# A spare landing buffer for the last input tile of the next batch, in an eight-core macaron layer

### What is the reference?

```python
def ffn(x, weight):
    return jnp.einsum('bsi,oi->bso', x, jnp.sign(weight))

def attn(h, W_basis, W_v, b_v, W_o, b_o):      # B,T,C = 32,2048,1024; R = 64; 16 heads
    latent = h @ W_basis.T                     # queries and keys alike, shared by the heads
    v = (h @ W_v.T + b_v).reshape(B, T, nh, hd).transpose(0, 2, 1, 3)
    scores = einsum('bqr,bkr->bqk', latent, latent) / sqrt(R)
    att = softmax(where(causal, scores, -inf))
    y = einsum('bqk,bhkd->bhqd', att, v)
    return y.transpose(0, 2, 1, 3).reshape(B, T, C) @ W_o.T + b_o

x = x + 0.5 * ffn(layernorm(x), ffn_weight)
x = x + attn(layernorm(x), ...)
x = x + 0.5 * ffn(layernorm(x), ffn_weight)
```

### What was edited?

A buffer `xsp` of the size of one tile is added. Tile 15 of the next batch entry is loaded into `xsp`; that load waits for the load of tile 11 and for the finish of the current entry's last four tiles, and no longer for the store of tile 15. GpSimd copies `xsp` to `x_sb` once the store and the load have ended. The statistics of tile 15 read `xsp`, and the finish of the last four tiles waits for the copy too.

```diff
+        xsp = _st.enter_context(nc.sbuf_tensor("xsp", [128, C], F32))
...
-        def emit_stat_tile(po, ti, gates):
+        def emit_stat_tile(po, ti, gates, src=None):
+            sv = src if src is not None else x_sb[:, ti * C:(ti + 1) * C]
...
             def emit_nx_stats(ti):
                 sevs = nx_stats.setdefault(ti // 4, [])
-                sevs += emit_stat_tile(po_nx, ti, [xin_tile[ti]])
+                sevs += emit_stat_tile(
+                    po_nx, ti, [xin_tile[ti]],
+                    src=(xsp[:, :] if ti == NT - 1 else None))
+                if ti == NT - 1:
+                    sevs.append(xsp_cp[0])
                 if ti % 4 == 3:
                     carry_finish_ffn1[ti // 4] = emit_finish(
                         po_nx, ti // 4, sevs)
...
                 if b + 1 < NB:
-                    xin_tile[ti] = S.op(
-                        "gpsimd",
-                        lambda e, b=b, g=g, t=t, ti=ti: e.dma_start(
-                            x_sb[:, ti * C:(ti + 1) * C],
-                            x_hbm[(b + 1) * 4 + g, :, t, :]),
-                        waits=[ev_xout[(b, ti)],
-                               xin_tile.get(ti - 4, carry_xin.get(ti + 12))],
-                        inc=f"dXI{ti % 4}", amt=16)
+                    if ti == NT - 1:
+                        xin_tile[ti] = S.op(
+                            "gpsimd",
+                            lambda e, b=b: e.dma_start(
+                                xsp[:, :], x_hbm[(b + 1) * 4 + 3, :, 3, :]),
+                            waits=[xin_tile.get(ti - 4,
+                                                carry_xin.get(ti + 12)),
+                                   finish_ffn1[3]],
+                            inc=f"dXI{ti % 4}", amt=16)
+                        xsp_cp[0] = S.op(
+                            "gpsimd",
+                            lambda e, ti=ti: e.tensor_copy(
+                                x_sb[:, ti * C:(ti + 1) * C], xsp[:, :]),
+                            waits=[ev_xout[(b, ti)], xin_tile[ti]], inc="G")
+                    else:
...
```

More of the change, by code:

```diff
@@ L241, in build_program @@
         tr_ev = [None, None]
-        def emit_stat_tile(po, ti, gates):
+        def emit_stat_tile(po, ti, gates, src=None):
+            sv = src if src is not None else x_sb[:, ti * C:(ti + 1) * C]
             evsum = S.op("vector",
-                         lambda e, po=po, ti=ti: e.reduce_sum(
-                             sums[:, po + ti:po + ti + 1],
-                             x_sb[:, ti * C:(ti + 1) * C], axis=AX.X),
+                         lambda e, po=po, ti=ti, sv=sv: e.reduce_sum(
+                             sums[:, po + ti:po + ti + 1], sv, axis=AX.X),
                          waits=gates, inc="V")
             evsq = S.op("scalar",
-                        lambda e, ti=ti: e.activation(
-                            dump[:, :], x_sb[:, ti * C:(ti + 1) * C], AF.Square),
+                        lambda e, ti=ti, sv=sv: e.activation(
+                            dump[:, :], sv, AF.Square),
                         waits=list(gates) + [evsq_rd_done[0]], inc="S")
@@ L848, in build_program @@
             nx_stats = {}
+            xsp_cp = [None]
             def emit_nx_stats(ti):
                 sevs = nx_stats.setdefault(ti // 4, [])
-                sevs += emit_stat_tile(po_nx, ti, [xin_tile[ti]])
+                sevs += emit_stat_tile(
[3 more added lines that the diff above has]
+                    sevs.append(xsp_cp[0])
                 if ti % 4 == 3:
@@ L866, in store_hook @@
                 if b + 1 < NB:
-                    xin_tile[ti] = S.op(
-                        "gpsimd",
-                        lambda e, b=b, g=g, t=t, ti=ti: e.dma_start(
-                            x_sb[:, ti * C:(ti + 1) * C],
-                            x_hbm[(b + 1) * 4 + g, :, t, :]),
-                        waits=[ev_xout[(b, ti)],
-                               xin_tile.get(ti - 4, carry_xin.get(ti + 12))],
-                        inc=f"dXI{ti % 4}", amt=16)
+                    if ti == NT - 1:
[13 more added lines that the diff above has]
+                    else:
+                        xin_tile[ti] = S.op(
+                            "gpsimd",
+                            lambda e, b=b, g=g, t=t, ti=ti: e.dma_start(
+                                x_sb[:, ti * C:(ti + 1) * C],
+                                x_hbm[(b + 1) * 4 + g, :, t, :]),
+                            waits=[ev_xout[(b, ti)],
+                                   xin_tile.get(ti - 4,
+                                                carry_xin.get(ti + 12))],
+                            inc=f"dXI{ti % 4}", amt=16)
                     if ti >= 1:
```

### What does the profiler show before the change?

The page is one execution under the profiler, slowest core; times in us unless marked ns, Lnnn a source line. Parts: engine busy times, 40 slices in busy tenths (PEclk is TensorE's granted clock), DMA queues, the critical chain, the costliest instruction groups (busy, mean ns, idle before and its releaser), DMA issues.

```text
span 4180.4 us, 53935 instructions; the slowest of 8 cores (4161.8 to 4180.4 us)
## 1 busy us (share of the span) xinstructions
PE 3661.5 (88%) x19856; PEld 1930.7 (46%) x19856; DVE 1720.3 (41%) x3039; ACT 815.4 (20%) x1306; POOL 234.8 (6%) x264
## 2 busy tenths in 40 slices
PE   2899788988899978889889998888898998898889
PEld 1445344544455534445444544444454454444444
DVE  5742233334673233333566223333366522333333
ACT  3321111111221111111222111112122211111111
POOL 1000000000100000000100000000010000100000
PEclk9999899999999989999999999999999998999999
DMA  4221334543200133445320122345431012245521
GB/s 140 93 79 41 116 111 136 182 161 132 106 1 31 41 128 117 151 154 187 126 76 1 41 81 101 121 150 188 166 117 45 11 41 106 83 139 166 176 97 71
DMA packets 113165, 440.10 MB, mean 105 GB/s; under 512 B 13552, under 2 KB 13552, under 8 KB 110864
## 3 DMA queue, kind: packets, MB, share of 16 engines
q1 hardware_dynamic: 85136, 335.84, 24.3%
q0 software_dynamic: 18560, 67.26, 4.5%
q10 hardware_dynamic: 9216, 33.56, 2.0%
HBM read 361.11 MB, written 75.50 MB: 104 GB/s over the span
## 4 chain that ended last, share of the span: by engine, by line
PE 78%; DVE 10%; ACT 4%; DMA 4%; issue 3%; DVEq 0%; ACTq 0%; POOLq 0%; SPq 0%
PE psB L397 10%; PE psC L397 10%; PE psB L764 8%; PE psB L543 8%; PE psC L764 8%; PE psC L543 8%; PE psD L817 7%; PE psD L820 6%; PE psD L331 4%; PE psE L686 3%; PE psF L514 2%; DMA vr<-v_scr 2%; DVE yfml L754 2%; DVE y L730 2%; PE psD L740 2%
## 5 line engine op out<-in xcount | busy, mean ns | idle before, releaser
L695 ACT ACTIVATE e_sb<-psE,cbias 128x128 f32<-128x128 f32 x544 | 200.0, 368 | 1401.6 <-PE psE L686 1401.4
L817 PE MATMUL psD<-vr,ehb 128*128 128x512 bf16 x1088 | 429.5, 395 | 28.3 <-DMA vr<-v_scr 10.4
L764 PE MATMUL psB<-warena,yfml 128*128 128x512 bf16 x1536 | 348.0, 384 | 90.4 <-DVE yfml L754 90.4
L820 PE MATMUL psD<-vr,ehb 128*128 128x512 bf16 x1088 | 425.1, 391 | 0.0
L331 PE MATMUL psD<-ident_sb,xh 128*128 128x128 f32 x1536 | 224.8, 297 | 196.5 <-DVE xh L317 170.2
L791 POOL TENSOR_TENSOR x_sb<-x_sb,tmpo 128x512 f32<-128x512 f32 x128 | 162.5, 1270 | 3402.7 <-DVE tmpo L779 3402.7
L764 PE MATMUL psC<-warena,yfml 128*128 128x512 bf16 x1536 | 342.0, 379 | 0.0
L250 ACT ACTIVATE dump<-x_sb 128x1024 f32<-128x1024 f32 x192 | 202.8, 1056 | 685.9 <-DVE x_sb L409 357.3
L708 DVE CAST ehb<-e_sb 128x128 bf16<-128x128 f32 x544 | 126.1, 232 | 468.6 <-ACT e_sb L695 461.7
L331 PEld LDWEIGHTS psD<-ident_sb,xh 128*128 128x128 f32 x1536 | 200.8, 155 | 238.8 <-issue 209.8
L543 PE MATMUL psB<-warena,xhi 128*128 128x512 bf16 x1024 | 305.4, 380 | 0.0
(11 more groups left out here) (111 smaller groups left out, 4625.5 us busy)
## 6 DMA issues: line engine op xcount, KB each, us to landing
vr<-v_scr SPq DMA_DIRECT2D x544, 512.0 KB, 4.5
x_sb<-x_in POOLq DMA_DIRECT2D x64, 512.0 KB, 3.9
v_scr<-vwl ACTq DMA_DIRECT2D x64, 512.0 KB, 2.6
y_out<-x_sb POOLq DMA_DIRECT2D x64, 512.0 KB, 2.9
warena<-wol_scr SPq DMA_DIRECT2D x8, 2048.0 KB, 13.0
warena<-wvl_scr SPq DMA_DIRECT2D x6, 2048.0 KB, 10.5
tmpo<-wo_t SPq DMA_DIRECT2D x8, 512.0 KB, 3.5
wol_scr<-warena SPq DMA_DIRECT2D x1, 4096.0 KB, 15.2
```

Of the source, the lines that this page charges most:

```text
L695: lambda e, esl=esl, es=es: e.activation(e_sb[:, es:es + 128], psE[:, esl:esl + 128], AF.Exp, bias=cbias[:, 0:1], scale=0.125),
L764: last = e.matmul(ps[:, 0:512], yfml[:, aoff + cc * 128: aoff + (cc + 1) * 128], warena[:, woff + cc * C + h * 512: woff + cc * C + (h + 1 ...
L817: e.matmul(pd[:, 0:512], ab[:, es:es + 128], vr[:, base + voff:base + voff + 512], start=(st and j == 0), stop=(sp and j == 2))
L820: e.matmul(pd[:, 512:1024], ab[:, es:es + 128], vr[:, base + voff + 512:base + voff + 1024], start=(st and j == 0), stop=(sp and j == 2))
```

### How fast was the old version?

| what | value |
|---|---|
| timed, median of 2 runs | 4500.01 us (4356.31 and 4643.70) |
| the profiled execution's own time | 4182.31 us |
| its span on the slowest core | 4180.4 us |
| PE busy | 3661.5 us, 88% of the span |
| DVE busy | 1720.3 us, 41% |
| ACT busy | 815.4 us, 20% |
| POOL busy | 234.8 us, 6% |
| HBM traffic | 361.11 MB read, 75.50 MB written, 104 GB/s over the span |
| chain that ended last | PE 78%, DVE 10%, ACT 4%, DMA 4%, issue 3% |

### Faster or slower?

Change in run time: -0.13%.

The changed kernel takes 0.9987 of the time of the kernel before, 95% interval 0.998 to 0.9993: of the 4188.29 us before that is 5.4 us less, by the interval 2.9 to 8.4 us. The medians of all executions are 4188.29 us before (41 runs) and 4183.53 us after (44 runs); single executions of either kernel lie up to some 610 us above that when one half of the chip runs at a lower TensorE clock, the ratio leaves those out, and the two early times of before (4356 and 4644 us) are by their size of that kind.

A forecast was written before the change was run, and what follows sets the result against it. TensorE was taken to bound the kernel, at 88% of the span. Three changes of batch at 3.2 us each gave 9.6 us (0.2%), so from 4500 us the forecast was 4490 us, range 4170 to 4640 us.

The forecast's parts named there:

- the three gaps: At the three changes of batch TensorE stands still 14.44 us; forecast to shrink 3.2 us each, 9.6 us in all.
- The step that failed: Tile 15's load, issued right behind its store at about 1115.4 us, was to land near 1119.2 us.
- the 3.3 us reckoned with: Store time and waiting ahead of tile 15's load, forecast to leave the chain at each change of batch.
- the strongest way to the other side: Overlapping load and store, or copy and reductions, slow each other; copy ends 4 us later, gaps grow 1 us, about 4503 us.
- The copy: GpSimd's added copy of 1024 columns, estimated at 1.3 to 2.5 us beside the reductions, ending near 1120.5 to 1121.8 us.
- The statistics of tile 14: VectorE's reductions of tile 14, two times about 1.22 us, were to end just as tile 15 lands near 1119.2 us.

### Why was the prediction wrong in its size?

What was right. The change was forecast to shorten the three gaps in which TensorE stands still at a change of batch, and only those, and it does shorten them: mean gap 14.16 us before, 12.24 us after. The place, the sign and the smallness (within 2%) hold.

The step that failed. It was said that the load of tile 15, once issued right behind the store of tile 15 instead of after it, would still take its 3.76 us and land at 1119.2 us, so that each gap would lose 3.2 us and the kernel 9.6 us. The kernel lost 5.4 us (2.9 to 8.4). (1119.2 us is a time in the trace of the slowest core, where TensorE stopped at 1113.4 us.) Over all cores and changes of batch the issue did come 3.0 us earlier, (8.90 - 3.83) - (6.98 - 4.92), near the 3.3 us reckoned with; the load then took 4.92 us instead of 3.83 us and gave 1.1 us of it back. **The main cause of what was measured: the change takes the wait for the store out of the chain, and the load, which now moves together with that store, gives back 1.1 of the 3.0 us.** With the store of tile 15 left out at the changes of batch, the load took 3.98 us and the gap fell from 12.24 to 10.70 us; 0.6 us of that is the load's earlier issue, the rest the shorter load. With the load issued by ScalarE, on another queue and 0.5 us ahead of the store, the store took 5.36 us instead of 3.12 us and the load 4.79 us in the mean, though in 14 of the 24 gaps only 3.7 to 4.3 us: two transfers at once cost each other time on different queues too, and what the load saves by going first the store pays. How much of the load's 1.1 us comes from standing behind the store was not separated. That they contend for the DMA engines fits the trace of the kernel before, where the store alone kept the 16 engines 0.91 busy in its fullest microsecond; whether the memory behind them has a part was not tried.

In terms of the forecast, the 9.6 us and the 5.0 us found in the gaps differ by 3 x 1.1 us for the longer load, 3 x 0.2 us for an issue that came 3.0 us earlier where the sum went by 3.2 us, and 3 x 0.25 us lost after the gap (below). The forecast named this overlap, but only as the strongest way to the other side, and left it out of the sum; the 3.76 us that it used had been measured on a load beside which no store of its core was moving. The Trainium skill, in "DMA: Bandwidth & Descriptors", section "Issuing engines are not separate DMA queues", says that transfers started by the scalar, sync or gpsimd engine run on the same 16 DMA engines and interleave. The run with the load on ScalarE's queue agrees: 5.36 us for the store beside the load of the other queue, against 2.94 us in the kernel before.

The copy. GpSimd's copy from the spare buffer was estimated at 1.3 to 2.5 us, beside the reductions; it takes 1.04 us, ends about 1.3 us before the second reduction of tile 15 in all 24 gaps and slows neither. It cost nothing.

The statistics of tile 14. They were held to end just as tile 15 lands, by the first change of batch of one core. In the changed kernel they end before it lands: VectorE waits 2.28 us for the load in the mean (1.81 us at the first change of batch on the slowest core). With the load of tile 15 issued ahead of the store of tile 13 this wait was gone, and the gap was 9.83 us.

A small loss after the gap. From the end of the gap to the second group of matmuls (into `psC`) of the next batch entry it takes 9.59 us before and 9.84 us after, so of the 1.92 us of gap 1.67 us arrive. Why these 0.25 us are lost was not tried. In both kernels the granted clock falls to half, the lower of its two levels, during the gap (0.50 from its seventh microsecond on) and is back at full (1.00) within 25 us of TensorE's stop on core 4 at the first change of batch.

The time forecast, 4490 us, was taken off 4500 us, the median of the two early times, and lies 306 us above the 4184 us measured; only the difference can be compared. The range, 4170 to 4640 us, was set by the same two times and was far wider than the matter needed: the executions that the ratio compares lie within 4174 to 4192 us.

### What carries over to other kernels?

A transfer that is moved up so that it overlaps with another does not keep the duration that it had alone: take the pair's time from first issue to last landing, here 5.5 to 5.9 us for a store of 2.9 us and a load of 3.8 us, and not the sum of waits removed. If a buffer of its own makes a load independent of a store, issue it so early that nothing waits for it, here two tiles ahead, and not right behind the last store: the load still took 4.7 us, beside another store, but the gap was 9.8 us that way and 12.2 us the other. Before moving a DMA to another engine's queue, look at what stands behind it there: an issue that waits holds back all that follow it.

### What did the runs show of the hardware?

- Two transfers of 512 KB at the same time on two different queues, the load issued by ScalarE 0.5 us ahead of GpSimd's store: the store 5.36 us instead of 2.94 us, the load 4.79 us instead of 3.83 us, in the mean. The load's times fall apart: 3.7 to 4.3 us in 14 gaps, 4.5 to 6.9 us in ten.
- In one queue the transfer that stands second pays most: behind the store the load took 4.92 us and the store 3.12 us; ahead of it the load took 4.65 us and the store 5.34 us.
- A store of 512 KB with a load of 512 KB and 4 MB of weight loads beside it on another queue took 12.15 us in the mean, 9.9 to 14.8 us, four times its 2.94 us in the kernel before, and the mean gap was 5.3 us longer than in the changed kernel.
- In the kernel before the DMA engines do nothing for about 2 us between the store and the load, and in after they hardly rest. The windows of 1 us that begin 1 us after the store's issue (busy time of PE, PEld, DVE, ACT and POOL, granted clock, DMA share, GB/s), before on core 2, then after on core 4, second change of batch:

```profile
2141.52:2142.52 1.00, 0.00 (x0) 0.00 (x0) 1.00 (x2) 0.48 (x1) 0.00 (x0) 1.00 0.91 369
2142.52:2143.52 1.00, 0.00 (x0) 0.00 (x0) 0.80 (x1) 0.00 (x0) 0.00 (x0) 0.61 0.39 156
2143.52:2144.52 1.00, 0.00 (x0) 0.00 (x0) 0.00 (x0) 0.00 (x0) 0.50 (x1) 0.50 0.00 0
2144.52:2145.52 1.00, 0.00 (x0) 0.00 (x0) 0.00 (x0) 0.00 (x0) 0.03 (x1) 0.50 0.34 33
2145.52:2146.52 1.00, 0.00 (x0) 0.00 (x0) 0.00 (x0) 0.00 (x0) 0.00 (x0) 0.50 0.64 229
```

```profile
2136.95:2137.95 1.00, 0.00 (x0) 0.00 (x0) 1.00 (x2) 0.40 (x1) 0.06 (x1) 1.00 0.93 373
2137.95:2138.95 1.00, 0.00 (x0) 0.00 (x0) 0.72 (x1) 0.00 (x0) 0.00 (x0) 0.77 0.70 184
2138.95:2139.95 1.00, 0.00 (x0) 0.00 (x0) 0.00 (x0) 0.00 (x0) 0.00 (x0) 0.50 0.58 229
```

The DMA engines are 0.93 and 0.70 busy in the two stretches in which the store moves and the load begins in after; before, they were at rest for a whole stretch between the two transfers. What the change wins is that rest.
